# Token variance of a ViT block's sorted rows: squares about the mean on ScalarE in place of a product of squares on TensorE

## The diff under test

For sorted quads the products of squares with 1/64, and the square of the whole tile that fed them, are gone. VectorE sums each of the eight groups of 64 elements of the rows that ScalarE had copied out; ScalarE multiplies the sums by -1/64 and squares each group with that as its bias, with the sum of the squares gathered by the instruction. The copy of the logits has 64 elements for each row instead of 72. ScalarE's square waits no longer for the end of the quad's attention, since it works on the quad before. TensorE turns the rows in front of the first part of the embedding. The last 8 quads are computed as before.

```diff
--- before.py
+++ after.py
@@ -55,7 +55,6 @@
     sorted_rows = store[0:WEIGHTS_AT].rearrange("(n r) -> n r", r=ROW)
     pair_weights = store[WEIGHTS_AT:LAST_AT + P * PAIR_COLS].rearrange("(c p h) -> c p h", p=P, h=PAIR_COLS)
     W_LO, W_HI, RSTD, ID = D, D + 1, D + 2, D + 3
-    RAW = 2 * E + 2
     NB = block_table.shape[1] // 2
 
     TURNS = DENSE * E
@@ -85,7 +84,6 @@
         tok_b, cls_tok, gamma, beta = (cols[:, j:j + 1] for j in range(4))
         mats_sb = sb("mats_sb", [P, 3, P])
         center, mean, identity = (mats_sb[:, j, :] for j in range(3))
-        mean_halves = mean[:, 0:P:D]
         ranks_sb = sb("ranks_sb", [P, 2, P])
         before, every = (ranks_sb[0:C, j, 0:C] for j in range(2))
         center_r = sb("center_r", [P, P], f32r)
@@ -150,7 +148,12 @@
         rsums = sb("rsums", [C, 4, 2])
 
         WIDE = [C, ROWS_BATCH, E]
-        raw = sb("raw", [C, 2, BATCH, CHUNKS, RAW])
+        raw = sb("raw", [C, 2, BATCH, CHUNKS, 2 * E])
+
+        row_total = sb("row_total", [C, PIECES])
+        neg_mean = sb("neg_mean", [C, PIECES])
+        squares = sb("squares", [C, 2, ROWS_BATCH])
+        row_squares = sb("row_squares", [C, PIECES, D])
         logits = sb("logits", [C, DENSE, CHUNKS, 2, E])
         scaled, rest, is_max, ranked, first, second, part_a, part_b = (
             sb(name, WIDE) for name in
@@ -216,6 +219,7 @@
         pv_done = sem("pv_done")
         h1_ready = sem("h1_ready")
         hT_done, hT_taken = sem("hT_done"), sem("hT_taken")
+        row_total_ready, neg_mean_ready, squares_ready = sem("row_total_ready"), sem("neg_mean_ready"), sem("squares_ready")
         xn2_ready = sem("xn2_ready")
         logits_done = sem("logits_done")
         logits_ready = sem("logits_ready")
@@ -537,14 +541,11 @@
                             pe.wait_ge(log2_ready, t - SPARSE)
 
                     def raw_logits():
-
-                        pe.wait_ge(sq2_ready, t)
+                        pe.wait_ge(xc2_ready, t)
                         for n in range(CHUNKS):
                             s = (n // 2) * N + START[n % 2]
-                            nc.tensor.matmul(xc_bank[0:C, RAW * n:RAW * n + 2 * E], xc2[:, s:s + C],
-                                             wr_block[:, :], start=True, stop=True)
-                            last = nc.tensor.matmul(xc_bank[0:C, RAW * n + 2 * E:RAW * n + RAW],
-                                                    stat2[:, s:s + C], mean_halves, start=True, stop=True)
+                            last = nc.tensor.matmul(xc_bank[0:C, 2 * E * n:2 * E * n + 2 * E], xc2[:, s:s + C],
+                                                    wr_block[:, :], start=True, stop=True)
                         last.then_inc(logits_done, 1)
 
                     def normed_logits():
@@ -580,13 +581,12 @@
                             .then_inc(xc1_done, 1)
                     if late:
                         first_biases()
+                    if ln2 and rows_of:
+                        turn_rows()
                     if emb and not late:
                         embedding(0)
-                    if ln2:
-                        if rows_of:
-                            turn_rows()
-                        else:
-                            second_variance()
+                    if ln2 and not rows_of:
+                        second_variance()
                     if emb and not late:
                         embedding(1)
                     if att and not ln1:
@@ -736,10 +736,9 @@
                     nc.scalar.activation(exp_gap[:, :], gap[:, :], ACT.Exp, scale=-1.0).then_inc(exp_gap_ready, 1)
 
                 def row_scales(batch):
-                    act.wait_ge(logits_ready, BATCH * batch + BATCH)
-                    variances = raw[:, batch % 2, :, :, 2 * E:RAW].rearrange("p q n a -> p (q n) a")
-                    nc.scalar.activation(log_var[:, :].rearrange("p (n a) -> p n a", a=2), variances, ACT.Ln,
-                                         bias=eps2[0:C, :], scale=1.0 + EPS).then_inc(log_var_ready, 1)
+                    act.wait_ge(squares_ready, BATCH * batch + BATCH)
+                    nc.scalar.activation(log_var[:, :], squares[:, batch % 2, :], ACT.Ln,
+                                         bias=eps2[0:C, :], scale=(1.0 + EPS) / D).then_inc(log_var_ready, 1)
                     act.wait_ge(log_var_ready, batch + 1)
                     r = ROWS_BATCH * batch
                     nc.scalar.activation(rows_flat[:, r:r + ROWS_BATCH, RSTD], log_var[:, :], ACT.Exp, scale=-0.5)\
@@ -775,6 +774,17 @@
                         wait(act, pv_done, 2 * t + q // 2)
                         nc.scalar.copy(probsT[0][:, :, :], pT_bank[0][0:C, 0:T].rearrange("p (c n) -> p c n", c=2))\
                             .then_inc(pT_ready[0], 1)
+
+                    def square_rows(u):
+                        act.wait_ge(row_total_ready, u + 1)
+                        nc.scalar.activation(neg_mean[:, :], row_total[:, :], ACT.Copy, scale=-1.0 / D).then_inc(neg_mean_ready, 1)
+                        act.wait_ge(neg_mean_ready, u + 1)
+                        for m in range(PIECES):
+                            r = u % BATCH * PIECES + m
+                            last = nc.scalar.activation(row_squares[:, m, :], rows_all[:, u, m, 0:D], ACT.Square,
+                                                        bias=neg_mean[:, m:m + 1],
+                                                        accum_out=squares[:, u // BATCH % 2, r:r + 1])
+                        last.then_inc(squares_ready, 1)
 
                     if phase == 2:
                         act.wait_ge(router_vec, VEC * batch + 13)
@@ -839,14 +849,13 @@
                         nc.scalar.activation(h_hi[p][:, :].rearrange("p (k n) -> p k n", k=2)[:, :, 1:N],
                                              tok_bank[:, 0:2 * PATCHES].rearrange("p (k n) -> p k n", k=2),
                                              ACT.Identity, bias=tok_b).then_inc(h_hi_ready, 1)
-                    if att:
+                    if ln2 and t - 1 < SPARSE:
+                        square_rows(t - 1)
+                    if att and t >= SPARSE:
                         act.wait_ge(xc2_ready, t + 1)
-                        if t < SPARSE:
-                            nc.scalar.activation(stat2[:, :], xc2[:, :], ACT.Square).then_inc(sq2_ready, 1)
-                        else:
-                            wait(act, xn2_ready, t - SPARSE)
-                            nc.scalar.activation(stat2[:, :], xc2[:, :], ACT.Square)
-                            nc.scalar.activation(sq2_hi[:, :], xc2[:, :], ACT.Square).then_inc(sq2_ready, 1)
+                        wait(act, xn2_ready, t - SPARSE)
+                        nc.scalar.activation(stat2[:, :], xc2[:, :], ACT.Square)
+                        nc.scalar.activation(sq2_hi[:, :], xc2[:, :], ACT.Square).then_inc(sq2_ready, 1)
 
                 def gelus(g):
                     act.wait_ge(z1_done, g + 1)
@@ -989,11 +998,12 @@
                     total = xc_bank[0:C, RANK_AT + BATCH * PAIRS:RANK_AT + (BATCH + 1) * PAIRS]
                     for r in range(first_step, end):
                         if r == 0:
+                            dve.wait_ge(logits_ready, BATCH * batch + BATCH)
                             dve.wait_ge(row_rstd_ready, batch + 1)
                         else:
                             dve.wait_ge(router_vec, VEC * batch + r)
                         if r == 0:
-                            own = raw[:, batch % 2, :, :, 0:2 * E]\
+                            own = raw[:, batch % 2, :, :, :]\
                                 .rearrange("p q n (a e) -> p (q n) a e", e=E)
                             scales = rows_flat[:, r0:r0 + ROWS_BATCH, RSTD].rearrange("p (n a) -> p n a", a=2)
                             step = nc.vector.tensor_tensor(scaled[:, :, :].rearrange("p (n a) e -> p n a e", a=2), own,
@@ -1235,7 +1245,7 @@
                         maxima(1)
                     route(0)
                     if ln2 and not rows_of:
-                        dve.wait_ge(sq2_ready, t)
+                        dve.wait_ge(sq2_ready, t - SPARSE)
                         nc.vector.tensor_tensor(sq2_lo[:, :], stat2[:, :], sq2_hi[:, :].bitcast(f32), ALU.subtract)\
                             .then_inc(sq2_lo_ready, 1)
                     if att:
@@ -1287,13 +1297,18 @@
                         nc.vector.tensor_copy(xnT[o][:, :, :, :],
                                               var_bank[0:C, :].rearrange("p (k j d) -> p k j d", k=2, j=2))\
                             .then_inc(xnT_ready, 1)
+                    if ln2 and rows_of:
+                        dve.wait_ge(hT_taken, t)
+                        wait(dve, neg_mean_ready, t - 1)
+                        nc.vector.tensor_reduce(row_total[:, :], rows_all[:, t - 1, :, 0:D], axis=AX.X, op=ALU.add)\
+                            .then_inc(row_total_ready, 1)
                     if ln2:
```

(4 more changed lines are left out.)

## The computation

```python
h = _L0_tok_ref(x, L0_tok_W, L0_tok_b)
h = jnp.concatenate([jnp.broadcast_to(cls_tok, (h.shape[0], 1, h.shape[2])), h], axis=1)
h = h + _L0_attn_ref(_layernorm(h, axis=-1), L0_attn_Wq, L0_attn_Wk)
h = h + _L0_ffn_ref(_layernorm(h, axis=-1), L0_ffn_gamma, ...)
...
# in _L0_ffn_ref, x being the tokens after _layernorm
mu = jnp.mean(x, axis=-1, keepdims=True)
var = jnp.mean(jnp.square(x - mu), axis=-1, keepdims=True)
xn = (x - mu) * jax.lax.rsqrt(var + EPS) * gamma + beta
logits = jnp.einsum('bsd,de->bse', xn, Wr) + br
top_vals, top_idx = jax.lax.top_k(logits, K)
w = jax.nn.softmax(top_vals, axis=-1)
```

## The kernel as it stood

| | us |
|---|---|
| median of three runs | 782.71 (781.3 to 787.25) |
| the profiled execution | 785.18 |
| its span in the profile | 783.3 |

### Its profile

One profiled execution on the slowest core, in us unless ns is written; L12 is line 12 of the kernel. 1 busy time (PEld: TensorE's weight loads), 2 busy tenths in 40 slices (PEclk: granted clock), 3 DMA queues, 4 the chain that ended last, 5 costly groups with the idle time before them and its releaser, 6 DMA issues.

```text
span 783.3 us, 18119 instructions
## 1 busy us (share of the span) xinstructions
PE 706.8 (90%) x5542; PEld 427.0 (55%) x5542; DVE 560.8 (72%) x1645; ACT 535.5 (68%) x1654; POOL 425.3 (54%) x474
## 2 busy tenths in 40 slices
PE   5999999999999999998999978569999999999970
PEld 3455655655655556555655545316666556666650
DVE  2576688788788777778788886626778677777760
ACT  1467676576576576676577666229998889998970
POOL 0310100176576575657576677403677767767774
PEclk9999999999999999999999995569999999999995
DMA  9667686566555564544544312396879979979630
GB/s 342 264 247 171 200 215 170 194 209 177 207 191 162 215 227 167 213 156 159 209 176 155 123 31 56 84 217 145 202 192 225 209 192 227 208 188 224 172 88 18
DMA packets 98021, 141.45 MB, mean 181 GB/s; under 512 B 51828, under 2 KB 87797, under 8 KB 93941
## 3 DMA queue, kind: packets, MB, share of 16 engines
q1 hardware_dynamic: 76437, 114.97, 48.6%
q10 hardware_dynamic: 9712, 14.33, 7.9%
q0 software_dynamic: 11776, 11.00, 5.2%
HBM read 123.60 MB, written 18.55 MB: 181 GB/s over the span
## 4 chain that ended last, share of the span: by engine, by line
PE 60%; DVE 17%; DMA 9%; ACT 5%; issue 4%; POOL 2%; SPq 2%; ACTq 0%; POOLq 0%; DVEq 0%
PE psum L476 12%; PE psum L515 6%; PE psum L501 6%; PE psum L612 4%; PE psum L685 4%; PE psum L667 3%; PE psum L697 3%; PE psum L489 3%; DMA out_sorted<-sorted_result,block_rows 3%; PE psum L658 3%; DMA block_pair<-store 3%; POOL out_sorted L1459 2%; PE psum L675 2%; DVE nmax L1207 2%; PE psum L544 2%
## 5 line engine op out<-in xcount | busy, mean ns | idle before, releaser
L1434 POOL DMA_INDIRECT store<-rows_all,row_at x192 | 199.3, 1038 | 61.4 <-issue 59.6
L1459 POOL DMA_INDIRECT out_sorted<-sorted_result,block_rows x176 | 174.1, 989 | 93.8 <-DVE sorted_result L1351 53.0
L476 PE MATMUL psum<-xt,tok_w_sb 128*64 128x392 f32 x768 | 154.1, 511 | 6.7 <-DMA xt<-x_in 6.7
L1446 POOL TENSOR_TENSOR h_store<-hidden_hi,hidden_lo 128x394 f32<-128x394 f32 x32 | 32.8, 1026 | 173.7 <-DVE hidden_lo L1310 129.5
L760 ACT ACTIVATE probs<-psum,nmax 99x197 f32<-99x197 f32 x256 | 107.3, 431 | 9.9 <-DVE nmax L1207 9.8
L870 ACT ACTIVATE pair_gelu<-psum,block_pair 128x128 f32<-128x128 f32 x352 | 98.0, 374 | 18.3 <-PE psum L687 17.0
L1207 DVE TENSOR_REDUCE nmax<-psum 99x2 f32<-99x394 f32 x128 | 69.0, 559 | 30.0 <-PE psum L489 29.6
L501 PEld LDWEIGHTS psum<-mats_sb,probs 99*99 99x99 f32 x512 | 54.1, 173 | 57.0 <-ACT probs L769 35.8
L501 PE MATMUL psum<-mats_sb,probs 99*99 99x99 f32 x512 | 70.2, 272 | 9.1 <-ACT probs L769 8.3
L1327 DVE SCALAR_TENSOR_TENSOR weighted<-psum,b_sb,wb 128x394 f32<-128x394 f32 x64 | 40.2, 628 | 50.9 <-PE psum L667 34.8
L476 PEld LDWEIGHTS psum<-xt,tok_w_sb 128*64 128x64 f32 x768 | 47.9, 137 | 51.7 <-issue 43.3
(11 more groups left out here) (185 smaller groups left out, 1511.2 us busy)
## 6 DMA issues: line engine op xcount, KB each, us to landing
xt<-x_in SPq DMA_DIRECT2D x31, 2352.0 KB, 9.3
block_pair<-store SPq DMA_DIRECT2D x176, 129.5 KB
wb<-w_rows ACTq DMA_DIRECT2D x32, 394.0 KB
block_rows<-store SPq DMA_DIRECT2D x176, 34.0 KB
store<-rows_all,row_at POOLq DMA_INDIRECT x192
out_sorted<-sorted_result,block_rows POOLq DMA_INDIRECT x176
xt<-x_in SPq DMA_DIRECT2D x3, 784.0 KB, 6.4
out_dense<-result ACTq DMA_DIRECT2D x7, 197.0 KB
```

The lines of the kernel that those rows point to most:

```text
L476: last = nc.tensor.matmul(tok_bank[D * half:D * half + D, 0:2 * PATCHES], tok_w_sb[:, c, :], xt[p][:, c, half, :], start=(c == 0), stop=(c ...
L1434: nc.gpsimd.indirect_dma_start(sorted_rows, bass.IndirectOffsetOnAxis(row_at[:, u // BATCH, r:r + 1], 0), rows_all[:, u, m, :], None).then ...
L1459: nc.gpsimd.indirect_dma_start(out_sorted, bass.IndirectOffsetOnAxis(block_rows[s][:, ID:ID + 1].bitcast(u32), 0), sorted_result[s][:, :], ...
```

## Measured

Slower: a run takes 1.1% more time than it did.

The kernel after takes 794.44 us (median of four runs, 790.65 to 794.5), the one before 783.84 us in the same comparison (781.3 to 787.25): 1.0107 times, 95% interval 1.0068 to 1.0146. It is slower, where a small gain was forecast.

What follows compares the result with a forecast made beforehand. TensorE was taken to pace the 24 sorted steps: 0.7 us of products saved per step, less 0.3 to 0.4 for the turned rows and more for ScalarE's lateness, kept 0.15, so 4 us in all; predicted 779 us, between 768 and 790.

Steps and rivals of the forecast that it cites:

- The products taken off TensorE: Sorted part of the step loop: four products of squares fewer on TensorE, 0.7 us a step, at most 17 us.
- VectorE's new sum: On VectorE each step: a sum over 99x512 adds 0.6 to 0.7 us, fitting its 0.6 us wait for the logits.
- ScalarE's lateness: Eight squares, 0.3 us each, 2.6 us with scaling, go into ScalarE's 2.9 us wait, ending 0.3 us after next maxima.
- What was kept of the gain: Sorted steps: of 0.7 us saved on TensorE, 0.15 us per step remains after losses, 24 x 0.15 = 4 us.
- The turned rows: On TensorE, rows turned before the embedding wait for VectorE's last sum: 0.3 to 0.4 us of the 0.7 lost.
- The way to slower: Squares over 0.4 us each start every step's exponentials 0.5 us late, nothing absorbs it: 12 us, so 794 us.

## Review

### Why the prediction was wrong

**The main cause.** The eight squares with sums on ScalarE come at the end of each step's list, in front of the next step's exponentials, and do not fit there. Without them (VectorE's sum, the moved rows and the missing products kept) the kernel took 775.3 us, with them 794.4 us; the kernel before took 784 to 785 us. So the change without its squares gains 1.35%, and the squares cost nearly twice that. Eight of them take 2.67 us, and the room between the scaling ahead of them and the next step's exponentials is 1.85 us: in a step without routing work the exponentials come 0.82 us late. With four squares in place of eight the kernel took 778.4 us.

**The products taken off TensorE: right.** The prediction put four products of squares at 0.7 us a step, with 17 us as the most. In a step without routing work TensorE's stretch with the router's products became 0.69 us shorter (1.41 to 0.72 us). The step itself fell from 13.81 to 13.22 us without the squares, 0.59 us of the 0.7; over the whole kernel 10 us came, not 17, since steps with routing work gave 0.1 to 0.8 us.

**VectorE's new sum: right.** It was put at 0.6 to 0.7 us, to fit into VectorE's wait of 0.6 us for the products. It took 676 ns, the copy behind it has 1.7 us of idle time left in 20 steps, and the kernel that keeps it and leaves out the squares gains.

**ScalarE's lateness: the step that failed.** The prediction put a square at an estimated 0.3 us and let the eight end 0.3 us after the first maxima. The order was right: they begin only behind VectorE's sum, for which ScalarE waits 1.2 us in each step (23.4 us in 20). Both sizes were off. One square took 335 ns and they followed each other every 0.334 us, so eight took 2.67 us and not 2.4. And the room behind the scaling of 208 ns was 1.85 us, where 2.4 us of squares that end 0.3 us late imply 2.1 us. So the next exponentials began 0.82 us late in a step without routing work, where four squares in place of eight still left ScalarE 0.32 us early. The 2.9 us that ScalarE had waited before its old square were no measure of this room. A group of 64 elements costs over three quarters of one of 197 (335 against 427 ns for an exponential), so little was saved by the squares being narrow. The Trainium skill, page "ScalarE: Activation LUTs", section "Rules for kernel authors", budgets about 0.3 us for an activation whose bias is a column of 128 values, and about 0.83 ns for each element; that would be 0.35 us for 64, an estimate by that page, and the trace's 335 ns agrees with it.

**The row scales: not in the prediction at all.** In every fourth step ScalarE also makes the logarithm and the exponential of 32 row scales ahead of the exponentials. Before the change both passed while ScalarE would have waited for the maxima anyway: the first attention exponential started 0.59 us behind the start of the maxima, as in any other step. Now they come on top of the squares, the start is 2.03 us behind, and VectorE, which multiplies the logits by these scales, waits 1.25 us. These steps went from 13.92 to 15.02 us. With the row scales made later in the step, and VectorE not waiting for them, they took 14.35 us; so about 0.67 us of each is due to the place of the row scales, and 0.67 us (from the 13.68 us without squares) to the squares. That kernel took 791.5 us, which is not clear of the noise against the kernel after, so the step lengths show this and not the whole time.

**What was kept of the gain: wrong.** The prediction kept 0.15 us per step as a mean over steps of one kind. Steps are of several kinds, and in the usual step of each kind (medians, us) the gain without the squares and the price of the late exponentials are these:

| step | before | without squares | after | exponentials late by |
|---|---|---|---|---|
| without routing work | 13.81 | 13.22 | 13.88 | 0.82 |
| with the row scales | 13.90 | 13.70 | 15.02 | 1.43 |
| the second of four | 13.88 | 13.63 | 14.35 | 0.82 |
| the third | 16.46 | 15.62 | 16.24 | 0.94 |
| the fourth | 14.14 | 14.05 | 14.05 | 0 |

The prediction let something absorb part of the lateness. Hardly anything does: two thirds to nine tenths of it come out as time of the step, whatever its kind. What differs is the gain against it. In steps without routing work the 0.59 us and the squares' 0.66 us cancel, in the third kind the gain is larger than the price, and in the steps with row scales and the ones behind them only 0.2 us stand against 1.3 and 0.7. Why the missing products give less in these was not tested. The sum over the loop is 11.1 us in the profiles.

**The turned rows: the loss put too high.** The prediction took 0.3 to 0.4 us a step for their new place in front of the embedding. TensorE does wait 0.17 to 0.18 us there, for VectorE. But without the squares 0.59 of the 0.69 us of products came out as time with the rows in this place, which leaves 0.1 us for a loss there, and in the third step of the loop, which has no squares yet, the rows in front took 13.29 us and the rows behind the embedding 13.61 us. With the squares kept and the rows turned behind the embedding again the kernel took 795.5 us, and its usual steps had the same lengths, since ScalarE's lateness set them. The rows behind the embedding without the squares were not run.

**The way to slower.** The prediction named it, with 794 us: squares of over 0.4 us each, so that exponentials come 0.5 us late in each of 24 steps with nothing to absorb it. The time came out so, but by luck, for the sum is another: a square took 0.335 us, the exponentials came 0.8 to 1.4 us late in all kinds of steps but one, where they were on time, TensorE's missing products paid for part, and most was lost in the steps with row scales.

**The clock.** TensorE's granted clock was 1.00 throughout the sorted part before. After the change TensorE's waits grew, and in the profiled execution two stretches ran in whole or in part at the lower of its two levels, 1.2 GHz instead of 2.4. After waits of 1.18 and 0.24 us it had a mean of 0.59 over 3 us, and that step took 17.9 us where it took 16.2 with the rows turned back. After a wait of 2.94 us it was 0.50 for 5.6 us, and that step took 18.3 us where the kernel with the rows turned back, with the same wait at full clock, took 15.9. Together they are 4.1 of the 11.1 us by which the profiled loop became longer, so about 7 us, an estimate, are left for the late ScalarE less what the missing products gave. The sorted part stayed at 1.00 in the profiles of the kernel before and of those with no squares and with four; of the three profiles with eight squares two have such stretches and one has none. That the late ScalarE brings them on is likely by this, and not shown, with one profile of each kernel. The Trainium skill, "TensorE: Matmul & The Clock Gate", section "What's actually happening", calls the clock two-valued and tells that its timing varies from run to run. The trace agrees with the first, as the 5.6 us were at 0.50 and the same step of the other kernel at 1.00; for the second it has only two kernels, in which the same wait was followed by 0.50 and by 1.00.

### What to carry to other kernels

Work moved into an engine's idle time is free only up to the moment at which the next instruction on that engine has its input: measure the gap to that moment from when the new work can begin, not from the old wait's length, and add what else stands in the same gap in any kind of step. Here four squares were free in a step without routing work and eight were not. And split a pipelined loop by the kinds of its steps before averaging: five steps of one kind carried half of the loss. Look at the clock of a step that stands out before its length is put into a mean.

### What was unexpected of the hardware

A wait of TensorE that was followed by full clock in the profile of one kernel was followed by 5.6 us at half the clock in that of another (2.94 us of idle time in both). A shorter wait, 1.53 us in the kernel that makes the row scales later in the step, was followed by such a stretch too: a window of 9 us around it had a mean granted clock of 0.62, and its step took 18.5 us where its neighbours of the same kind took 14.35 us.
